# Cross-attention statistics kernel: three phases a head of 3, 3 and 2 key tiles instead of four of 2, and x*std + mean on GpSimd

## What was changed

The phases of a head become three, of key tiles 0 to 2, 3 to 5, and 6 and 7. Job n of the maxima uses bank pair (n + 1) % 2 instead of n % 2; the column sums now borrow pair 0, the transpose still pair 1. The score of tile 4's first half goes ahead of maximum 4. VectorE's two additions of the first three tiles come a phase earlier. On ScalarE the root (with its table loads) and the reading of the sums are in the last of three phases of the group's first head, and the squared mean goes ahead of the reading of the products. GpSimd does x*std and + mean in place, one instruction of 128x1024 each, where VectorE did two of 128x512 each (for the last two groups VectorE still does them, with tensor_tensor). The reciprocals are multiplied by the mask with a tensor_reduce over a copy of the mask that the DMA broadcasts to the four heads. In the first stage's last batch, the wait for the first head's rows comes one maximum earlier.

```diff
...
     JOBS = 8
-    SCRATCH_PAIR = 1
+    SUM_PAIR, TURN_PAIR = 0, 1
...
             cols = slice(half * self.QH, (half + 1) * self.QH)
-            mm = pe.matmul(self.qk_max[:, n % 2, half, :], self.q_sb[0:self.MAX_ROW, s, n * P:(n + 1) * P],
+            mm = pe.matmul(self.qk_max[:, (n + 1) % 2, half, :], self.q_sb[0:self.MAX_ROW, s, n * P:(n + 1) * P],
                            self.k_sb[0:self.MAX_ROW, s, cols], start=True, stop=True)
...
         pe.wait_ge(self.max_taken, jobs)
-        pe.transpose(self.qk_max[0:self.KT, self.SCRATCH_PAIR, 0, 0:P], self.negmax[:, j % 2, :],
+        pe.transpose(self.qk_max[0:self.KT, self.TURN_PAIR, 0, 0:P], self.negmax[:, j % 2, :],
                      self.ident[:, :]).then_inc(self.turned, 1)
...
     KT = T // P
-    PHASES = 4
-    PER = KT // PHASES
+    TILES = ((0, 1, 2), (3, 4, 5), (6, 7))
+    PHASES = len(TILES)
     SCALE = float(HD) ** -0.5
...
         sq_raw = sb("sq_raw", [P, T], F32)
-        prod_mean = sb("prod_mean", [P, 2, T], F32)
-        x_std = sb("x_std", [P, 2, T], F32)
-        prod, mean = prod_mean[:, 0, :], prod_mean[:, 1, :]
-        x_sb, std = x_std[:, 0, :], x_std[:, 1, :]
+        mean = sb("mean_", [P, T], F32)[:, :]
+        std = sb("std", [P, T], F32)[:, :]
+        x_sb = sb("x_sb", [P, T], F32)[:, :]
         sq = sb("sq", [P, T], F32)
...
         sum_c = sb("sum_c", [P, GH, T // P], F32)
-        recip_c = sb("recip_c", [P, GH, T // P], F32)
+        recip_mask = sb("recip_mask", [P, 2, GH, T // P], F32)
         recip_m = sb("recip_m", [P, GH, T // P], F32)
-        mask_c = sb("mask_c", [P, T // P], F32)
         ab = sb("ab", [P, 2], F32)
...
         def _(pe):
-            def scores(g, j, kt):
-                if kt == 0:
+            def scores(g, j, kt, half):
+                if kt == 0 and half == 0:
                     pe.wait_ge(maxrow_in[j], 32 * (g + 1))
-                for half, cols in enumerate(halves()):
-                    i = 2 * KT * j + 2 * kt + half
-                    wait(pe, probs_ready, TILES_PER_GROUP * g + before_in_bank(i) + 1)
-                    pe.matmul(score[:, bank_of(i), :], k_sb[0:ROWS, j, kt * P:(kt + 1) * P],
-                              q_sb[0:ROWS, j, cols], start=True, stop=True).then_inc(score_ready, 1)
+                i = 2 * KT * j + 2 * kt + half
+                wait(pe, probs_ready, TILES_PER_GROUP * g + before_in_bank(i) + 1)
+                pe.matmul(score[:, bank_of(i), :], k_sb[0:ROWS, j, kt * P:(kt + 1) * P],
+                          q_sb[0:ROWS, j, halves()[half]], start=True, stop=True).then_inc(score_ready, 1)
...
                 head = 4 * g + j
-                pe.wait_ge(probs_ready, 2 * KT * head + 2 * PER * (p + 1))
+                pe.wait_ge(probs_ready, 2 * KT * head + 2 * TILES[p][-1] + 2)
                 if p == 0:
...
                     wait(pe, pv_taken, head)
-                for kt in range(PER * p, PER * (p + 1)):
+                for kt in TILES[p]:
                     for half, cols in enumerate(halves()):
...
                         if p == 1 and has_head(g, j + 1):
-                            mx.turn(pe, g, j + 1, JOBS * (head + 2) + 2 if has_head(g, j + 2) else JOBS * HEADS)
-                        for kt in range(PER * p, PER * (p + 1)):
-                            after_sums = kt == 1 and j == 1 and exists(g - 1)
-                            if after_sums:
-                                scores(g, j, kt)
-                                pe.wait_ge(sums_taken, 2 * g)
+                            mx.turn(pe, g, j + 1,
+                                    JOBS * (head + 2) + len(TILES[0]) if has_head(g, j + 2) else JOBS * HEADS)
+                        for kt in TILES[p]:
+                            if kt == 4:
+                                scores(g, j, kt, 0)
                             if has_head(g, j + 2):
-                                if kt == 3:
+                                if kt == 1 and j == 1 and exists(g - 1):
+                                    pe.wait_ge(sums_taken, 2 * g)
+                                if kt == 4:
                                     pe.wait_ge(mx.rows_done, head + 2)
                                 mx.max_job(pe, g, j + 2, kt)
-                            if not after_sums:
-                                scores(g, j, kt)
+                            if kt != 4:
+                                scores(g, j, kt, 0)
+                            scores(g, j, kt, 1)
                         if p:
...
                     act.wait_ge(sums_ready, 2 * f + half + 1)
-                    act.activation(sum_sb[:, cols], qk_max[:, mx.SCRATCH_PAIR, half, :], ACT.Copy
+                    act.activation(sum_sb[:, cols], qk_max[:, mx.SUM_PAIR, half, :], ACT.Copy
                                    ).then_inc(sums_taken, 1)
...
                     for p in range(PHASES):
-                        for kt in range(PER * p, PER * (p + 1)):
+                        for kt in TILES[p]:
                             exp(g, j, kt)
+                        if p == 0 and j == 0 and exists(g - 2):
+                            mean_squared(g - 2)
                         if p == 0 and j:
...
                             square_v(g, j + 2)
-                        if j == 0 and p == 0 and exists(g - 2):
-                            mean_squared(g - 2)
-                        if j == 0 and p == 1 and exists(g - 2):
+                        if p == 1 and j == 0 and exists(g - 2):
                             normalise(g - 2)
-                        if j == 0 and p == 2 and exists(g - 2):
                             relu(g - 2)
-                        if j == 0 and p == 3 and exists(g - 2):
+                        if p == 2 and j == 0 and exists(g - 2):
                             root(g - 2)
-                        if j == 0 and p == 3 and exists(g - 1):
+                        if p == 2 and j == 0 and exists(g - 1):
                             take_sums(g - 1)
...
                         if has_head(g, j + 2):
-                            for n in range(PER * p, PER * (p + 1)):
+                            for n in TILES[p]:
                                 mx.take_max(dve, g, j + 2, n)
-                        if p >= 2:
-                            add_first(g, j, p - 2)
+                        if p:
+                            add_first(g, j, p - 1)
                         if is_last(g) and j > LATE and p == 0:
                             add_late(j - 1)
-                        if j == 1 and p in (0, 1) and exists(g - 2):
-                            times_std(g - 2, p)
                         if j == 2 and p == 0 and exists(g - 1):
...
                             take_ab(g - 1)
-                        if (j, p) in ((2, 1), (3, 0)) and exists(g - 2):
-                            plus_mean(g - 2, j - 2)
...
                 pool.tensor_tensor(sq[:, :], sq[:, :], std, ALU.subtract).then_inc(var_done, 1)
+
+            def times_std(f):
+                pool.wait_ge(std_done, f + 1)
+                pool.wait_ge(xn_done, f + 1)
+                pool.tensor_tensor(x_sb, x_sb, std, ALU.mult).then_inc(prod_done, 2)
+
+            def plus_mean(f):
+                pool.wait_ge(prod_done, 2 * f + 2)
+                pool.tensor_tensor(x_sb, x_sb, mean, ALU.add).then_inc(out_done, 2)
...
                         variance(g - 2)
+                    if j == 1 and exists(g - 2):
+                        times_std(g - 2)
+                    if j == 2 and exists(g - 2):
+                        plus_mean(g - 2)
                     if j == 3 and exists(g - 1):
...
...
```

More of the change, by code:

```diff
@@ L153, in take_max @@
             wait(dve, self.turned, head - 1)
-        dve.tensor_reduce(self.negmax[:, j % 2, n:n + 1], self.qk_max[:, n % 2, :, :], AX_XY, ALU.max,
+        dve.tensor_reduce(self.negmax[:, j % 2, n:n + 1], self.qk_max[:, (n + 1) % 2, :, :], AX_XY, ALU.max,
                           negate=True).then_inc(self.max_taken, 1)
@@ L159, in take_rows @@
         head = 4 * g + j
-        turned = self.qk_max[0:self.KT, self.SCRATCH_PAIR, 0, 0:P]
+        turned = self.qk_max[0:self.KT, self.TURN_PAIR, 0, 0:P]
         dve.wait_ge(self.turned, head + 1)
@@ L601, in first_heads @@
                 if MAX1 <= t < MAX1 + mx.KT:
-                    if t == MAX1 + 1:
+                    if t == MAX1:
                         pe.wait_ge(mx.rows_done, 1)
@@ L769, in sums_to_queries @@
                     "h (p e) -> p h e", p=P)).then_inc(sums_in, 16)
-                sp.dma_start(mask_c[:, :], mask_f[bass.ds(f, 1), :].rearrange(
-                    "a (p e) -> p (a e)", p=P)).then_inc(sums_in, 16)
+                sp.dma_start(recip_mask[:, 1, :, :], mask_f[bass.ds(f, 1), :].rearrange(
+                    "a (p e) -> p a e", p=P).broadcast_to([P, GH, T // P])).then_inc(sums_in, 16)
             def recip_to_channels(f):
@@ L856, in sums @@
                     for h in range(GH):
```

(11 more changed lines are left out.)

## What the kernel has to compute

```python
# x, kv: (8, 512, 1024) f32; 16 heads of 32 channels; mask all true
q = einsum('oc,bct->bot', Wq, x) + bq      # likewise k, v from kv
attn = softmax(q * scale @ k, axis=-1)     # per head 1024 x 1024
mean = attn @ v
ex2  = attn @ (v * v)
std  = sqrt(relu(ex2 - mean * mean))
xn   = masked_instance_norm(x)
out  = (xn * std + mean) * mask
```

## Where the time went without the edit

| | |
|---|---|
| time, median of 3 runs | 2778.91 us (2777.11 to 2781.59) |
| the profiled execution: its own time, its span | 2780.19 us, 2778.1 us |
| stretch 1000 to 1600 us: busy TensorE, VectorE, ScalarE, GpSimd | 585.5, 519.4, 401.3, 480.9 us |
| stretch 1000 to 2600 us: reductions of maxima (8 a head) on VectorE | 752, mean 1214 ns |
| same stretch: a GpSimd addition of 128x1024 | mean 2377 ns |
| same stretch: a VectorE step of x*std or + mean, 128x512 (4 a group) | mean 1228 ns |
| granted TensorE clock, mean of the span; stretch 1000 to 2600 us | 0.991; 1.00 |

### One profiled run, no edit

How to read it: one execution, slowest core, us unless ns; L and a number is a source line. 1 busy time by engine, 2 the same in 40 slices (tenths; PEclk the granted TensorE clock), 3 DMA queues, 4 the chain that set the end, 5 groups by cost and what they waited for, 6 DMA issues and landing times.

```text
span 2778.1 us, 43986 instructions
## 1 busy us (share of the span) xinstructions
PE 2659.7 (96%) x11136; PEld 1420.7 (51%) x11136; DVE 2181.5 (79%) x2176; ACT 1654.3 (60%) x2948; POOL 1721.7 (62%) x730
## 2 busy tenths in 40 slices
PE   6999999989999999999999999999999999999995
PEld 5888888744444444444444444444444444444442
DVE  6555555568888888888888888888888888888886
ACT  4333333245666666666666666666666666666664
POOL 1000000057788888888888777888888888777772
PEclk9999999999999999999999999999999999999998
DMA  7666666523333333333333333333333333333332
GB/s 251 230 229 223 233 216 226 174 62 87 88 98 97 92 97 94 92 92 92 92 92 97 97 92 96 94 94 94 94 94 94 94 94 92 92 92 92 92 93 70
DMA packets 203156, 327.41 MB, mean 118 GB/s; under 512 B 70960, under 2 KB 123312, under 8 KB 203120
## 3 DMA queue, kind: packets, MB, share of 16 engines
q1 hardware_dynamic: 203120, 326.97, 39.7%
HBM read 190.26 MB, written 101.97 MB: 105 GB/s over the span
## 4 chain that ended last, share of the span: by engine, by line
PE 66%; ACT 7%; issue 4%; DVE 0%; DMA 0%; ACTq 0%; POOL 0%; POOLq 0%; SPq 0%; DVEq 0%
PE pv L843 32%; PE qk_max L138 17%; PE score L831 16%; ACT probs L912 4%; ACT L946 1%; ACT x_std L946 1%; PE qk_max L145 1%; ACT sum_sb L925 1%; ACT L912 0%; ACT x_std L931 0%; PE qk_max L857 0%; ACTq L911 0%; ACT pv_sb L919 0%; DMA recip<-recip_rows 0%; DVE last L1011 0%
## 5 line engine op out<-in xcount | busy, mean ns | idle before, releaser
L154 DVE TENSOR_REDUCE negmax<-qk_max 128x1 f32<-128x1024 f32 x1024 | 1205.1, 1214 | 259.5 <-PE qk_max L138 259.1
L912 ACT ACTIVATE probs<-score 128x512 f32<-128x512 f32 x2048 | 1066.4, 602 | 573.5 <-PE score L831 565.9
L843 PE MATMUL pv<-probs,vv_sb 128*64 128x512 f32 x4096 | 995.2, 607 | 0.0
L1110 POOL TENSOR_TENSOR last<-last,probs 128x1024 f32<-128x1024 f32 x378 | 898.4, 2377 | 32.7 <-POOL last L1106 0.5
L1106 POOL TENSOR_TENSOR last<-probs 128x1024 f32<-128x1024 f32 x126 | 298.9, 2372 | 953.2 <-ACT probs L912 953.2
L831 PE MATMUL score<-q_sb,k_sb 99*128 99x512 f32 x2048 | 675.2, 406 | 58.6 <-ACT probs L912 58.6
L138 PE MATMUL qk_max<-k_sb,q_sb 97*128 97x512 f32 x2048 | 705.4, 426 | 9.3 <-PEq L206 6.8
L138 PEld LDWEIGHTS qk_max<-k_sb,q_sb 97*128 97x128 f32 x2048 | 337.7, 189 | 387.7 <-DVE negmax L154 224.7
L831 PEld LDWEIGHTS score<-q_sb,k_sb 99*128 99x128 f32 x2048 | 385.9, 189 | 246.6 <-ACT probs L912 173.2
L997 DVE TENSOR_REDUCE first<-probs 128x512 f32<-128x1536 f32 x256 | 489.9, 1914 | 1.9 <-ACT probs L912 1.9
L843 PEld LDWEIGHTS pv<-probs,vv_sb 128*64 128x64 f32 x4096 | 249.1, 136 | 431.1 <-issue 345.7
(11 more groups left out here) (70 smaller groups left out, 1699.7 us busy)
## 6 DMA issues: line engine op xcount, KB each, us to landing
q_sb<-q_hi SPq DMA_DIRECT2D x256, 128.0 KB
k_sb<-k_hi SPq DMA_DIRECT2D x256, 128.0 KB
raw<-x SPq DMA_DIRECT2D x32, 512.0 KB, 7.0
raw<-kv SPq DMA_DIRECT2D x32, 512.0 KB, 3.4
q_hi<-out_hi SPq DMA_DIRECT2D x32, 512.0 KB, 2.7
q_lo<-out_lo SPq DMA_DIRECT2D x32, 512.0 KB, 4.0
k_hi<-out_hi SPq DMA_DIRECT2D x32, 512.0 KB, 2.7
k_lo<-out_lo SPq DMA_DIRECT2D x32, 512.0 KB, 3.6
```

The source lines that it names most:

```text
L154: dve.tensor_reduce(self.negmax[:, j % 2, n:n + 1], self.qk_max[:, n % 2, :, :], AX_XY, ALU.max, negate=True).then_inc(self.max_taken, 1)
L843: mm = pe.matmul(pv[64 * half:64 * half + 64, :], vv_sb[:, j, kt, :], probs[:, j % 2, kt, cols], start=(kt == 0), stop=(kt == KT - 1))
L912: act.activation(probs[:, j % 2, kt, cols], score[:, bank_of(i), :], ACT.Exp, scale=SCALE).then_inc(probs_ready, 1)
L1110: pool.tensor_tensor(last5[:, :], last5[:, :], probs[:, j % 2, kt, :], ALU.add).then_inc(last_added, 1)
```

## Forecast, written ahead of the run

TensorE was taken to bound the attention stage, busy 585 of 600 us. 4 x 0.28 + 0.4 = 1.5 us a group, times about 31, is 46 us, taken as 40: 2738 us, range 2715 to 2764.

## Timing with the edit

Run time went down by 1.8%.

| | before | after |
|---|---|---|
| median time | 2780.25 us (4 runs, on the same chip) | 2730.72 us (2729.55 to 2731.64, 4 runs) |
| ratio | | 0.9823, 95% interval 0.981 to 0.9835 |
| profiled execution: its own time, its span | 2780.19 us, 2778.1 us | 2729.55 us, 2727.7 us |

A forecast was written before the change was run, and what follows sets the result against it.

The forecast's parts named there:

- One change of work fewer in a head: TensorE's attention stage: three phases a head remove one change between maxima with scores and value products, saving 0.38 us.
- I charge 0.1 us twice a head: Three-tile phases: the third maximum, waiting for its bank pair, starts near 2.1 us instead of 1.95; cost 0.1 us, twice a head.
- The transpose no longer in the next maximum's way: Bank pairs of the maxima: the transpose no longer takes the next maximum's pair, worth 0.1 us.
- VectorE's x*std + mean "bounded nothing": Moving x*std + mean to GpSimd fits there; the 4.9 us VectorE loses bounded nothing.
- The wait for the root and the sums: Once a group, the 1.26 us wait for root, table loads and sums shrinks 0.4 us, covered by a longer product block.
- The 6 us taken off, from 46 to 40: Whole kernel: the summed gain of 46 us was taken as 40, as ScalarE's side work lands in longer phases.
- The strongest way to slower: Long phases: third maximum and score both wait 0.3 us, 0.6 against 0.38 saved, giving 2800 us; chance of slower 0.10.
- 4 x 0.28 + 0.4: Gain per group: 0.28 us in each of four heads plus 0.4 us from the shorter wait, 1.5 us.

## Looking back

### Why the prediction's number was right and its reason mostly wrong

The forecast was 2738 us (2715 to 2764); measured were 2730.7 us. The number was right by luck. The main cause of the 49.5 us is not that a head has one phase fewer. It is three small changes of order and place that keep TensorE from waiting for a group's side work on ScalarE and VectorE: the kernel before with only these three (the squared mean ahead of the copy of the products, the second maximum ahead of its scores after the column sums, x*std + mean on GpSimd), still with four phases of two tiles, took 2733.0 us against 2781.2. For the last of the three the new phases and bank pairs can stand in: with x*std + mean back on VectorE the changed kernel took 2731.9 us.

In what follows, a plain head is one from whose transpose of the maxima to the next no side work of a group holds TensorE up, and a usual group is the median one.

- **One change of work fewer in a head, 0.38 us.** The term was sound and was eaten. It was to leave 0.28 us in each head, 1.1 us a group; the plain head went from 15.82 to 15.79 us. The step that failed is "I charge 0.1 us twice a head" for the third tile. The wait itself was as charged: the third maximum came 2.05 us after the phase began instead of 1.95. But the third tile cost 0.18 us, since the weights of the score behind that maximum were loaded late too, and that pair took 0.56 us instead of 0.46. Twice 0.18 us is 0.36 of the 0.38 saved. With the reductions cut to half their width the plain head fell to 15.52 us, and in the kernel before it did not move (15.81): the wait is for VectorE, and only three-tile phases have it.
- **The transpose no longer in the next maximum's way, 0.1 us a head.** Nothing of it shows in a plain head. Before, a maximum there waited 0.2 us in the two heads of a group in which VectorE was late with the rows, 0.1 us a head on average. The size was thus about right, but it is the same time that the next term gives.
- **VectorE's x*std + mean "bounded nothing".** Wrong for the kernel before: moved alone it shortened the usual group by 0.36 us. Put back into the three-phase kernel it cost nothing (66.65 us a group against 66.62, 2731.9 us). So in the change as a whole it and the new phases and bank pairs do the same thing once. That GpSimd had room for it was right.
- **The wait for the root and the sums, 1.26 us, to shrink by 0.4 "since a longer product block covers it".** It shrank by 0.48 us, to 0.78, but not for that reason. ScalarE was back at its exponentials 2.04 us after the sums before and 2.05 us after. TensorE had one more job, the head's second maximum, ahead of the score that waits; four phases with the job in that place wait 0.79 us. And with the table loads taken out, the head with the sums shrank by 1.05 us in the kernel before and by 0.95 in the changed one: the longer block hides at most a tenth of a microsecond more of them.
- **The place of the squared mean.** It was not in the sum; alone it took 0.52 us from the head with the sums, and undone in the changed kernel it cost 10.2 us in all.
- **The 6 us taken off, from 46 to 40, since ScalarE's side work lands in longer phases.** It went the other way: the head with most of that side work gained the most, 1.12 of the 1.51 us.
- **The strongest way to slower, 0.3 us of waiting in each three-tile phase.** It went that way, with 0.18 us, just enough to take back what a phase fewer gave.

Per group that is about 0.5 us for the squared mean, 0.5 for the second maximum, 0.36 for VectorE's late rows and 0.1 for the rest, 1.5 us; the term for the second maximum was not run alone but is what the four-phase kernel with all three parts leaves for it (68.13 - 66.73 - 0.36 - 0.49 = 0.55). The prediction had the same 1.5 us from 4 x 0.28 + 0.4. Two of its errors cancelled: the three heads without the sums were to gain 0.84 us and gained 0.38, and the head with them was to gain 0.68 us and gained 1.12.

### What to carry to other kernels

A change that bundles a new tiling with a new order of side work should be priced part by part: here the order and place of side work gave nearly all of it (2733.0 us with the old tiling, 2730.7 with the new), and could be had without the tiling. Before making a stage longer to save its fixed cost, count what rotates inside it: with two bank pairs, the third maximum of a phase waited for the reader of the first, and a wait of 0.1 us cost nearly as much again in the pair behind it. When an in-order engine must wait for a late partner, put the jobs that don't need that partner ahead of the wait.

### What the runs showed of the hardware that was not expected

A kernel whose usual group (a group of four heads, the median one) became shorter need not become faster. In the kernel before, two of 30 groups are 69.6 us long, not 68.1. From one of them, the windows view (length; busy time of TensorE, its weight loads, VectorE, ScalarE and GpSimd; granted clock, DMA share, GB/s), with the idle time after the sums in the first row:

```profile
1603.70:1608.20 4.50, 3.24 (x23) 1.23 (x21) 2.33 (x2) 4.44 (x7) 4.18 (x3) 1.00 0.42 102
1608.20:1608.60 0.40, 0.40 (x2) 0.40 (x3) 0.00 (x0) 0.40 (x2) 0.40 (x1) 1.00 0.66 164
1608.60:1612.00 3.40, 3.40 (x9) 0.98 (x9) 2.37 (x2) 1.02 (x3) 1.66 (x1) 0.50 0.08 19
1612.60:1616.50 3.90, 3.90 (x19) 1.83 (x17) 3.56 (x5) 3.26 (x7) 0.00 (x0) 1.00 0.11 19
```

and TensorE's timeline there:

```profile
1608.20 0.51 PE L831 MATMUL score<-q_sb,k_sb 99*128 99x512 f32 x1 [1.26 <-ACT probs L912]
1608.55 0.98 PE L138 MATMUL qk_max<-k_sb,q_sb 97*128 97x512 f32 x2
1609.46 3.20 PE L843 MATMUL pv<-probs,vv_sb 128*64 128x512 f32 x8
```

From about 0.4 us after the idle 1.26 us on, the clock granted to TensorE was down for 3.4 us to half, the level of 1.2 GHz instead of 2.4, and the eight product matmuls took 3.20 us instead of 1.94. Only some of the groups with that idle time are hit, and none in the profiled runs whose usual wait after the sums is 0.8 us or less:

| kernel | idle after the sums, us | groups with the clock at half, of 30 |
|---|---|---|
| before | 1.26 | 2 |
| before, x*std + mean on GpSimd | 1.28 | 9 |
| before, each reduction of maxima over half the keys | 1.26 | 7 |
| before, squared mean ahead of the copy | 1.26 | 10 |
| before, Square for the root, so no table loads | 0.22 | 0 |
| four phases with three side parts | 0.79 | 0 |
| after | 0.78 | 0 |

The other four variants of the changed kernel, with a wait of 0.79 us or less, have no such group either.

The Trainium skill, page "TensorE: Matmul & The Clock Gate", section "A second HAM failure mode: psum-queue depth-cycling", tells of a kernel in which TensorE idles briefly between groups of matmuls, often enough for the clock to go back and forth between its two levels. The traces here agree that a short idle time can come before such a fall; they differ in that one idle time of 1.26 us in a group of 68 us went before it. Why the shorter groups were hit seven to ten times and the kernel before twice, no run here shows; it made three edits that saved 0.36 to 0.49 us a group measure as 2 to 3 us in all. Of the change's 49.5 us about 3 are the two groups that it no longer loses, by the profiled executions.
